# Normalising sixteen rows ahead in the attention, casting transfers in 4096-byte runs, and the routing steps spread anew

## The chip, the cores and the metric

The kernel runs on the 8 cores of one Trainium2 chip (trn2). Each core computes one of eight sequences, with no exchange between cores. The metric is the device time of the slowest core in microseconds.

## What is computed

One adaptive-LayerNorm block per core: a linear attention over 4096 tokens of width 1024, then a feed-forward in which every token takes a light network (width 512) and 1024 selected tokens also a heavy one (width 4096).

```python
mod = (silu(c) @ wmod).reshape(8, 6, 1, -1)           # sa, ca, ga, sb, cb, gb
h = layernorm(x) * (1 + ca) + sa
x = x + ga * attn(h)      # cumsum over tokens of exp(k1 h) * values, over cumsum of exp(k1 h)
h = layernorm(x) * (1 + cb) + sb
x = x + gb * ffn(h)
# ffn: light = gelu(rms_norm(h) @ w1 + b1) @ w2 + b2 for all tokens
#      s = h @ routing_token; scores = coor_descent(s, 1152, 50 iterations); top 1024 tokens
#      the selected tokens get heavy = the same with width 4096 added
```

## The kernel before, in words

The 4096 tokens are 32 chunks ("rows" in what follows) of 128 tokens. x stays in the on-chip memory for the whole kernel, one 1024-wide stretch per chunk (`xrow(T, c)`). Each engine has its own hand-written program, and semaphores order them; every engine works through its own program in order, and so does each queue of transfers. There is no planner: what stands first in an engine's program is done first.

**Attention** (101 to 455 us): one loop over 32 chunks on each engine. In chunk c ScalarE does: exponentials of the gates (`exps`, L496), the first normalisation of c+1 (`normed`, L482), the second variance of c-3 (`second_var`, L508), the heads of c-1 out of PSUM (`heads_out`, L526), the transposed row c+1 out of PSUM (`turned`, L489), and for later rows the squares and the sum of the first normalisation (`row_squares`, L474, of c+8; `row_sum`, L469, of c+9, so up to chunks 23 and 22). TensorE projects keys and values, makes running sums, and projects the output of c-1 (L1258). VectorE forms the gates (`gates`, L950 to L956), shares, weighted values, and adds the residual.

**Rows normalised ahead.** From chunk PRE_AT + 1 = 24 on, each attention chunk also normalises one row for the light network: `second_scale` and `second_shift` on VectorE (L1027, L1033, a buffer `h2`), `norm_sq` on ScalarE (L541), two small steps `inv_norm` on GpSimd (L379, L381), `norm_scale` on ScalarE (L552) into `outbf`, and a store of `outbf` to `d_h` in DRAM issued by SyncE (`spill`, L300). As there is one `outbf`, `norm_scale(n)` waits until the store of row n-1 has landed. In these chunks `second_var` comes after `turned`. NPRE = 8 rows go this way; the light loop reloads them (`reload`, L309). `second_rstd` (L514, L517) turns variances into factors, in two groups of 16 rows, at chunk 20 and at the end.

**Casting transfers.** Once all of x is loaded, GpSimd issues ten transfers from DRAM to DRAM that turn the weights from f32 into bf16: four each of 2048 KB (written) for hw1 and hw2, two of 1024 KB for lw1 and lw2 (L368 to L372). They are waited for at the end of the attention (light weights) and in the light loop. The stores to `d_h` are on another queue of the same 16 DMA engines.

**Light loop** (486 to 666 us): one slot per chunk. TensorE transposes row c+7, runs the second light matmul of c (`light_w2`) and a quarter of the first matmul of the next group of four (`light_w1`, L1334); ScalarE copies (L618), applies the GELU (L627) and does `norm_sq(c+9)` and `norm_scale(c+8)`; VectorE adds the result to x (L1124, L1126), scales and shifts row c+10 and works on the selection. SyncE stores y and spills rows from 8 on. The selection is a generator: 147 small steps (49 iterations of three: L667, L671, L674), of which 36 before the loop and two at each `pop(SLOT_POPS)`, eight a slot; then, from slot DIG_SLOT = 14 on, two further pieces a slot on VectorE and on TensorE: a search by eight digits, positions, and sixteen "hot" comparisons, ending in the list `goff` (L754) in slot 28. GpSimd issues the four loads of hw1 (L404), each behind an `inv_norm` and a wait for y stores, since they overwrite x.

**Heavy stage** (666 to 920 us): after the loop's last addition and with the gathered rows (L414), TensorE transposes them (L1382), VectorE scales them (L1143), and the heavy matmuls follow (L1393).

Of the kernel before, what the change touches and what calls it, by code (L numbers as in the profile page):

```python
# [10 lines left out]
AF = mybir.ActivationFunctionType  # L11
# [6 lines left out]
NCH = 32  # L18
# [3 lines left out]
NITER = 49  # L22
# [243 lines left out]
def sp_program(e, T, S):  # L266
# [51 lines left out]
    e.dma_start(T["lists"], T["c_lists"]).then_inc(S["jsh"], 16)  # L318
    e.dma_start(T["jsh"], T["c_jsh"]).then_inc(S["jsh"], 16)

    for n in range(4, NPRE):
        reload(n)
    for c in range(NCH):
        if NPRE <= c + 8 < NCH:
            spill(c + 8)
        if c >= 4:
            e.wait_ge(S[f"y{c % 4}"], 16 * (c // 4))
        e.wait_ge(S["l_xo"], c + 1)
        e.dma_start(T["y"][c * 128:(c + 1) * 128, :], xrow(T, c)).then_inc(S[f"y{c % 4}"], 16)
# [7 lines left out]
def pool_program(e, T, S):  # L337
# [27 lines left out]
    for k in range(NXS):  # L365
        e.wait_ge(S["x", k], 16 * (NCH // NXS))
    for p in range(4):
        e.dma_start(T["d_hw1"][p * 256:(p + 1) * 256, :], T["hw1"][p * 256:(p + 1) * 256, :]).then_inc(S["cast1"], 16)  # L368
    for p in range(4):
        e.dma_start(T["d_hw2"][p * 1024:(p + 1) * 1024, :], T["hw2"][p * 1024:(p + 1) * 1024, :]).then_inc(S["cast2"], 16)  # L370
    e.dma_start(T["d_lw1"], T["lw1"]).then_inc(S["cast2"], 16)
    e.dma_start(T["d_lw2"], T["lw2"]).then_inc(S["cast2"], 16)  # L372

    def inv_norm(n):
        j = n % 2
# [18 lines left out]
    e.dma_start(T["onesqb"], T["c_usq"][:, 0:128]).then_inc(S["usq"], 16)  # L394
    e.dma_start(T["usqb"], T["c_usq"][:, 128:256]).then_inc(S["usq"], 16)
    for n in range(NPRE, NCH):
        inv_norm(n)
        if n >= 14 and (n - 14) % 4 == 0:
            p = (n - 14) // 4
            if p < 4:  # L400
                for k in range(4):
                    e.wait_ge(S[f"y{k}"], 16 * (p + 1))
                e.wait_ge(S["cast1"], 64)
                e.dma_start(T["v_hw1b"][:, p * 8192:(p + 1) * 8192].rearrange("p (s o) -> p s o", s=8),  # L404
                            T["d_hw1"].rearrange("(s p) o -> p s o", p=128)[:, :, p * 1024:(p + 1) * 1024]).then_inc(S[f"hw1_{p}"], 16)
# [26 lines left out]
def act_program(e, T, S):  # L432
# [67 lines left out]
    def second_var(c):  # L500
        e.wait_ge(S["mean2"], c + 1)
        if c > 0:
            e.wait_ge(S["sq2"], c)
        if c == PRE_AT - 2:
            e.wait_ge(S["ln_sq"], NCH - NBN)
        if c >= PRE_AT - 2:
            e.wait_ge(S["n2"], min(c + 3 - PRE_AT, NPRE))
        e.activation(T["jkA"] if c < PRE_AT - 2 else T["jkB"], xrow(T, c), AF.Square, bias=T["nm"][:, c:c + 1],  # L508
                     accum_out=T["vc"][:, c:c + 1]).then_inc(S["sq2"], 1)

    def second_rstd(k):
        e.wait_ge(S["sq2"], 16 * k + 16)
        rs = T["rs2"][:, 16 * k: 16 * k + 16]
        e.activation(rs, T["vc"][:, 16 * k: 16 * k + 16], AF.Ln, scale=T["kcol"][:, 1:2],  # L514
                     bias=T["kcol"][:, 2:3]).then_inc(S["act"], act.up())
        e.wait_ge(S["act"], act.n)
        e.activation(rs, rs, AF.Exp, scale=T["kcol"][:, 3:4]).then_inc(S["rs2"], 1)  # L517
# [11 lines left out]
    def norm_sq(n):  # L529
        j = n % 2  # L530
        e.wait_ge(S["h2b"], n + 1)
        if n >= 2:
            e.wait_ge(S["kn_a"], n - 1)
        if n < NPRE:
            e.wait_ge(S["sq2"], PRE_AT + n - 2)
        if n >= NPRE:
            e.wait_ge(S[f"sp{n % 4}"], 16 * (n // 4))
            e.wait_ge(S["l_tp"], n - 3)
        tile = T["h2t"][j] if n >= NPRE else T["h2"]
        row = T["hl"][n % 4] if n >= NPRE else T["jkB"]  # L540
        e.activation(row, tile, AF.Square, scale=1.0 / 32.0,  # L541
                     accum_out=T["n2c"][:, j:j + 1]).then_inc(S["n2"], 1)
# [25 lines left out]
    for c in range(NCH):  # L568
        exps(c)
        if c in RSTD_AT:  # L570
            first_rstd(RSTD_AT[c])
        late = PRE_AT < c <= PRE_AT + NPRE
        if c + 1 < NCH:
            normed(c + 1)
        if late:
            norm_sq(c - PRE_AT - 1)
        elif c >= 3:
            second_var(c - 3)
        if c == 20:
            second_rstd(0)  # L580
        if c == 1:
            for half, bank in enumerate(("pX", "pCR")):
                e.wait_ge(S["ga_mm"], half + 1)
                e.copy(T["v_GAb"][:, half * 512:(half + 1) * 512], T[bank]).then_inc(S["ga_ev"], 1)
        if c > 0:
            heads_out(c - 1)
        if late:
            norm_scale(c - PRE_AT - 1)
        if c + 1 < NCH:
            turned(c + 1)  # L590
        if late:
# [8 lines left out]
    heads_out(NCH - 1)  # L600
    second_var(NCH - 2)
    second_var(NCH - 1)
    second_rstd(1)
    e.wait_ge(S["s1"], NCH)
    e.wait_ge(S["gbb"], 1)
    e.activation(T["GBb2"], T["h2x"], AF.Copy, scale=2.0).then_inc(S["gb_ev"], 1)
# [29 lines left out]
    light_gelu(0, 2)  # L636
    stage_h(5)
    light_gelu(0, 3)
    norm_sq(8)
    stage_h(6)  # L640
    for c in range(NCH):
        g, t = c // 4, c % 4
        if c + 7 < NCH:
            stage_h(c + 7)
        if c + 9 < NCH:
            norm_sq(c + 9)
        if c + 8 < NCH:
# [141 lines left out]

PRE_POPS = 36  # L790
SLOT_POPS = 2
DIG_SLOT = -(-(3 * NITER - PRE_POPS) // (4 * SLOT_POPS))
NSTEP = 3 * NITER


def dve_program(e, T, S, nc):
# [232 lines left out]
    def second_shift(n):  # L1029
        h = T["h2t"][n % 2] if n >= NPRE else T["h2"]  # L1030
        e.wait_ge(S["h2a"], n + 1)
        e.wait_ge(S["rs2"], n // 16 + 1)
        e.scalar_tensor_tensor(h, h, T["rs2"][:, n:n + 1], T["SBb"], ALU.mult, ALU.add).then_inc(S["h2b"], 1)  # L1033

    scored = 0
# [44 lines left out]
    residual_b(NCH - 2)  # L1080
    second_mean(NCH - 2)
    score(NCH - 2)
    second_scale(NPRE)
    second_shift(NPRE)
    residual_a(NCH - 1)
    residual_b(NCH - 1)
    second_mean(NCH - 1)
    score(NCH - 1)
    e.wait_ge(S["rs2"], 2)
    e.wait_ge(S["s1"], NCH)  # L1090
    e.tensor_tensor(T["s_sb"], T["s_sb"], T["rs2"], ALU.mult).then_inc(S["dve"], dve.up())
    e.wait_ge(S["dve"], dve.n)
# [20 lines left out]
    for s in range(4):  # L1113
        w = T["v_lw2b"][:, s * 1024:(s + 1) * 1024]
        e.tensor_tensor(w, w, T["GBb2"], ALU.mult).then_inc(S["lwf"], 1)
    second_scale(NPRE + 1)
    second_shift(NPRE + 1)
    pop(PRE_POPS)
    for c in range(NCH):
        xc = xrow(T, c)  # L1120
# [6 lines left out]
        pop(SLOT_POPS)  # L1127
        if DIG_SLOT <= c < DIG_SLOT + 16:
            next(routing, None)
        if c + 10 < NCH:  # L1130
            second_scale(c + 10)
            pop(SLOT_POPS)
            second_shift(c + 10)
            pop(SLOT_POPS)
        if DIG_SLOT <= c < DIG_SLOT + 16:
            assert not steps
            next(routing, None)
# [360 lines left out]
```

## Time and profile before

| | |
|---|---|
| median of three runs | 927.12 us (924.88 to 927.18) |
| profiled execution, first to last instruction | 920.3 us (slowest core; the cores range from 914.4 to 920.3) |
| TensorE busy | 754.1 us (82%) |
| VectorE busy | 504.9 us (55%) |
| ScalarE busy | 417.9 us (45%) |
| GpSimd busy | 86.5 us (9%) |
| attention, light loop, heavy stage, about | 354, 180, 254 us |
| casting transfers | 8 of 2048 KB and 2 of 1024 KB |

The profile is of one execution on the slowest core. Start times are in us from the first instruction, durations in us. PE is TensorE, DVE is VectorE, ACT is ScalarE, POOL is GpSimd, SP is SyncE; the number behind L is the line of the kernel. An engine's idle time before an instruction is put down to the one that ended it. In the views of the DMA queues, q0 carries what GpSimd issues and q1 what SyncE and ScalarE issue; a packet is one piece moved by one of the 16 DMA engines. The chain of work that ended last goes back from the last instruction, at each step to what released it.

### The profile page before, as it was taken

How to read it: one execution, taken by the hardware profiler on the slowest of the kernel's cores; microseconds unless marked ns; L12 is line 12 of the kernel's file. 1: busy time of each engine (PE TensorE's matmuls, PEld its weight loads, DVE VectorE, ACT ScalarE, POOL GpSimd, SP SyncE). 2: the span in 40 equal slices, each digit the busy share in tenths (PEclk: the TensorE clock that was granted, in tenths of full speed). 3: DMA queues.
4: the chain of work that ended last, by engine and by line, in shares of the span. 5: the costliest groups of instructions: out<-in, count | busy, mean ns of one | idle time of the engine just before them, and what ended most of it. 6: DMA issues, size and time to landing. Idle time of an engine off the chain costs nothing.

```text
span 920.3 us, 15239 instructions; the slowest of 8 cores (914.4 to 920.3 us)
## 1 busy us (share of the span) xinstructions
PE 754.1 (82%) x4600; PEld 374.6 (41%) x4674; DVE 504.9 (55%) x1361; ACT 417.9 (45%) x800; POOL 86.5 (9%) x144
## 2 busy tenths in 40 slices
PE   0745588989999999599668887779879999999995
PEld 0722244545555555244333333333334444444442
DVE  3336768777778779499877998884420011000010
ACT  1222147767878877377556666454014300143000
POOL 7021000010000000000101111111220000100001
PEclk9998699999999999799978999789979999999998
DMA  8999993269999999300512565343495011200112
GB/s 170 173 208 201 238 159 101 93 182 103 108 116 115 114 113 107 60 24 35 173 35 104 220 232 216 139 178 127 134 312 171 1 24 24 47 0 1 24 23 46
DMA packets 33201, 106.98 MB, mean 116 GB/s; under 512 B 5537, under 2 KB 5793, under 8 KB 32546
## 3 DMA queue, kind: packets, MB, share of 16 engines
q0 software_dynamic: 16800, 61.09, 40.4%
q1 hardware_dynamic: 16130, 44.90, 13.8%
q8 instruction: 40, 0.66, 0.3%
q14 instruction: 39, 0.32, 0.2%
q10 hardware_dynamic: 192, 0.02, 0.0%
HBM read 112.53 MB, written 48.23 MB: 175 GB/s over the span
## 4 chain that ended last, share of the span: by engine, by line
PE 61%; issue 12%; DVE 10%; DMA 8%; ACT 5%; POOL 1%; DVEq 1%; ACTq 0%; another core or an unknown queue 0%; POOLq 0%; SPq 0%
PE pX L1393 6%; PE pCR L1393 6%; PE pVA L1216 6%; PE pVB L1218 6%; PE pX L1258 5%; PE pCR L1258 5%; DMA WVb<-WV 5%; PE pVB L1409 3%; PE pCB L1409 3%; PE pCA L1408 3%; PE pVA L1408 3%; ACT ob L526 3%; DMA d_h<-ob 2%; PE pX L1334 1%; PE pT L1188 1%
## 5 line engine op out<-in xcount | busy, mean ns | idle before, releaser
L1218 PE MATMUL pVB<-WVb,hT 128*128 128x512 bf16 x256 | 99.9, 390 | 0.5 <-issue 0.3
L1216 PE MATMUL pVA<-WVb,hT 128*128 128x512 bf16 x252 | 98.5, 391 | 0.3 <-DVE big L1007 0.3
L1258 PE MATMUL pX<-OWb,ob 128*128 128x512 bf16 x256 | 62.1, 386 | 16.5 <-DVE OWb L904 15.9
L1393 PE MATMUL pX<-OWb,x 128*128 128x512 bf16 x248 | 61.2, 386 | 2.5 <-DVE OWb L1143 2.1
L1153 DVE TENSOR_TENSOR h<-pVA,Rb 128x512 f32<-128x512 f32 x4 | 2.8, 692 | 109.0 <-PE pVB L1411 109.0
L1258 PE MATMUL pCR<-OWb,ob 128*128 128x512 bf16 x256 | 61.7, 384 | 0.0
L1393 PE MATMUL pCR<-OWb,x 128*128 128x512 bf16 x252 | 60.8, 383 | 0.2
L655 ACT ACTIVATE WVb<-pX,hcol 128x512 bf16<-128x512 f32 x16 | 11.0, 687 | 101.1 <-PE pX L1393 101.1
L526 ACT ACTIVATE ob<-pX,bvF 128x128 bf16<-128x128 f32 x128 | 36.5, 367 | 27.1 <-PE pX L1244 27.1
L1258 PEld LDWEIGHTS pX<-OWb,ob 128*128 128x128 bf16 x256 | 25.1, 99 | 47.7 <-issue 18.6
L379 POOL TENSOR_SCALAR n2g<-n2c 128x1 f32<-128x1 f32 x32 | 7.0, 220 | 384.2 <-ACT big L541 226.9
L962 DVE SCALAR_TENSOR_TENSOR big<-x,nm,Rb 128x1024 bf16<-128x1024 f32 x32 | 40.8, 1276 | 0.6 <-DVE nm L944 0.4
L618 ACT COPY OWb<-pT 128x1024 bf16<-128x1024 bf16 x32 | 32.3, 1011 | 18.9 <-PE pT L1322 15.9
L482 ACT ACTIVATE hbf<-x,nb,rs 128x1024 bf16<-128x1024 f32 x32 | 39.6, 1239 | 0.7 <-DVE nb L861 0.5
L1393 PEld LDWEIGHTS pX<-OWb,x 128*128 128x128 bf16 x256 | 25.2, 99 | 33.0 <-issue 4.0
L1143 DVE TENSOR_TENSOR OWb<-pT,hcol 128x1024 bf16<-128x1024 bf16 x4 | 4.9, 1219 | 60.9 <-PE pT L1382 60.9
L1258 PEld LDWEIGHTS pCR<-OWb,ob 128*128 128x128 bf16 x256 | 25.4, 99 | 31.4 <-issue 2.2
L1393 PEld LDWEIGHTS pCR<-OWb,x 128*128 128x128 bf16 x256 | 25.3, 99 | 31.2 <-issue 1.7
L1216 PEld LDWEIGHTS pVA<-WVb,hT 128*128 128x128 bf16 x256 | 25.4, 99 | 29.4 <-issue 3.1
L526 ACT ACTIVATE ob<-pCR,bvF 128x128 bf16<-128x128 f32 x128 | 37.0, 397 | 0.0
L1218 PEld LDWEIGHTS pVB<-WVb,hT 128*128 128x128 bf16 x256 | 25.6, 100 | 27.8 <-issue 2.7
L1334 PE MATMUL pX<-OWb,WVb 128*128 128x512 bf16 x127 | 35.3, 427 | 1.9 <-ACT OWb L618 1.7
(339 smaller groups left out, 1793.1 us busy)
## 6 DMA issues: line engine op xcount, KB each, us to landing
x<-x_in SPq DMA_DIRECT2D x32, 512.0 KB, 12.6
d_hw<-hw POOLq DMA_DIRECT2D x8, 2048.0 KB, 89.2
y<-x SPq DMA_DIRECT2D x32, 512.0 KB, 3.1
x<-d_hw POOLq DMA_DIRECT2D x8, 2048.0 KB, 14.7
x<-wmod POOLq DMA_DIRECT2D x24, 512.0 KB, 51.5
d_h<-ob SPq DMA_DIRECT2D x20, 256.0 KB, 2.2
WVb<-WV POOLq DMA_DIRECT2D x4, 512.0 KB, 41.7
OWb<-OW POOLq DMA_DIRECT2D x4, 512.0 KB, 67.2
```

Source lines behind the costliest of these rows:

```text
L482: e.activation(T["hbf"], xrow(T, c), AF.Identity, bias=T["nb1"][:, c:c + 1], scale=T["rs1"][:, c:c + 1]).then_inc(S["hn"], 1)
L526: e.activation(T["outT"][:, b * 128:(b + 1) * 128], bank[:, (b % 4) * 128:(b % 4 + 1) * 128], AF.Identity, bias=T["bvF"][:, b:b + 1]).then ...
L618: e.copy(T["hTg"][g % 2].rearrange("p (k n) -> p k n", k=8)[:, :, t * 128:(t + 1) * 128], T["pT"].rearrange("p (k n) -> p k n", k=8)).then ...
L655: e.activation(T["gTh"][b], T["w1ps"][b % 2], AF.Gelu, bias=T["hb1c"][:, b:b + 1]).then_inc(S["h_gel"], 1)
L962: e.scalar_tensor_tensor(T["jkD"], xrow(T, c), T["nm"][:, c:c + 1], T["Rb"], ALU.add, ALU.mult, accum_out=T["s_sb"][:, c:c + 1]).then_inc( ...
L1216: e.matmul(T["pVA"], T["hT"][:, j * 128:(j + 1) * 128], T["WVb"][:, j * 1024: j * 1024 + 512], start=(j == 0), stop=(j == 7))
L1218: m = e.matmul(T["pVB"], T["hT"][:, j * 128:(j + 1) * 128], T["WVb"][:, j * 1024 + 512: (j + 1) * 1024], start=(j == 0), stop=(j == 7))
L1258: m = e.matmul(T[bank], T["outT"][:, j * 128:(j + 1) * 128], T["OWb"][:, j * 1024 + half * 512: j * 1024 + half * 512 + 512], start=(j == ...
L1334: m = e.matmul(T["w1ps"][b % 2], T["v_lw1b"][:, j * 512 + b * 128: j * 512 + (b + 1) * 128], T["hTg"][g % 2][:, j * 512:(j + 1) * 512], st ...
L1393: m = e.matmul(T["w1ps"][b % 2], T["v_hw1b"][:, at: at + 128], T["hTg"][j][:, s * 512:(s + 1) * 512], start=(s == 0), stop=(s == 7))
L1408: e.matmul(pa, lhs, T["v_hw2b"][:, b * 1024: b * 1024 + 512], start=(b == 0), stop=False)
L1409: e.matmul(pb, lhs, T["v_hw2b"][:, b * 1024 + 512:(b + 1) * 1024], start=(b == 0), stop=False)
```

## The change

NPRE goes from 8 to 16 and PRE_AT from 23 to 15: rows 0 to 15 are normalised in chunks 16 to 31 of the attention, and the light loop normalises rows 16 to 31 only. Rows 8 and 9 are thus no longer handled between the two loops. Variances become factors in three groups (rows 0 to 7 at chunk 12, 8 to 15 at chunk 20, the rest at the end). All casting transfers get a largest run of 4096 bytes. Reloads of rows 8 to 15 join the light loop's stores. The loads of hw1 stand ahead of `inv_norm` of rows 16, 20, 24 and 28 in place of behind that of 14, 18, 22 and 26. In slots 0 to 5 of the light loop VectorE takes twelve selection steps, as nothing is normalised there; DIG_SLOT becomes 11. Waits are added where two writers now share a scratch buffer on ScalarE.

```diff
@@ -27,8 +27,11 @@
 NEARLY = 17
 
 NXS = 8
-NPRE = 8
-PRE_AT = 23
+NPRE = 16
+PRE_AT = 15
+CAST_RUN = 4096
+RS2_GROUPS = ((0, 8), (8, 16), (16, 32))
+RS2_AT = {12: 0, 20: 1}
 NBN = 12
 NGRP = NCH // 4
 
@@ -251,6 +254,10 @@
     T["lb1c"], T["hb1c"] = T["hcol"][:, 16:20], T["hcol"][:, 20:52]
 
 
+def rs2_group(n):
+    return [k for k, (lo, hi) in enumerate(RS2_GROUPS) if lo <= n < hi][0]
+
+
 def xrow(T, c):
     return T["x"][:, c * STR: c * STR + 1024]
 
@@ -318,9 +325,11 @@
     e.dma_start(T["lists"], T["c_lists"]).then_inc(S["jsh"], 16)
     e.dma_start(T["jsh"], T["c_jsh"]).then_inc(S["jsh"], 16)
 
-    for n in range(4, NPRE):
+    for n in range(4, 10):
         reload(n)
     for c in range(NCH):
+        if 10 <= c + 10 < NPRE:
+            reload(c + 10)
         if NPRE <= c + 8 < NCH:
             spill(c + 8)
         if c >= 4:
@@ -365,11 +374,11 @@
     for k in range(NXS):
         e.wait_ge(S["x", k], 16 * (NCH // NXS))
     for p in range(4):
-        e.dma_start(T["d_hw1"][p * 256:(p + 1) * 256, :], T["hw1"][p * 256:(p + 1) * 256, :]).then_inc(S["cast1"], 16)
+        e.dma_start(T["d_hw1"][p * 256:(p + 1) * 256, :], T["hw1"][p * 256:(p + 1) * 256, :], max_dma_last_dim=CAST_RUN).then_inc(S["cast1"], 16)
     for p in range(4):
-        e.dma_start(T["d_hw2"][p * 1024:(p + 1) * 1024, :], T["hw2"][p * 1024:(p + 1) * 1024, :]).then_inc(S["cast2"], 16)
-    e.dma_start(T["d_lw1"], T["lw1"]).then_inc(S["cast2"], 16)
-    e.dma_start(T["d_lw2"], T["lw2"]).then_inc(S["cast2"], 16)
+        e.dma_start(T["d_hw2"][p * 1024:(p + 1) * 1024, :], T["hw2"][p * 1024:(p + 1) * 1024, :], max_dma_last_dim=CAST_RUN).then_inc(S["cast2"], 16)
+    e.dma_start(T["d_lw1"], T["lw1"], max_dma_last_dim=CAST_RUN).then_inc(S["cast2"], 16)
+    e.dma_start(T["d_lw2"], T["lw2"], max_dma_last_dim=CAST_RUN).then_inc(S["cast2"], 16)
 
     def inv_norm(n):
         j = n % 2
@@ -394,15 +403,14 @@
     e.dma_start(T["onesqb"], T["c_usq"][:, 0:128]).then_inc(S["usq"], 16)
     e.dma_start(T["usqb"], T["c_usq"][:, 128:256]).then_inc(S["usq"], 16)
     for n in range(NPRE, NCH):
+        if (n - 14) % 4 == 2:
+            p = (n - 16) // 4
+            for k in range(4):
+                e.wait_ge(S[f"y{k}"], 16 * (p + 1))
+            e.wait_ge(S["cast1"], 64)
+            e.dma_start(T["v_hw1b"][:, p * 8192:(p + 1) * 8192].rearrange("p (s o) -> p s o", s=8),
+                        T["d_hw1"].rearrange("(s p) o -> p s o", p=128)[:, :, p * 1024:(p + 1) * 1024]).then_inc(S[f"hw1_{p}"], 16)
         inv_norm(n)
-        if n >= 14 and (n - 14) % 4 == 0:
-            p = (n - 14) // 4
-            if p < 4:
-                for k in range(4):
-                    e.wait_ge(S[f"y{k}"], 16 * (p + 1))
-                e.wait_ge(S["cast1"], 64)
-                e.dma_start(T["v_hw1b"][:, p * 8192:(p + 1) * 8192].rearrange("p (s o) -> p s o", s=8),
-                            T["d_hw1"].rearrange("(s p) o -> p s o", p=128)[:, :, p * 1024:(p + 1) * 1024]).then_inc(S[f"hw1_{p}"], 16)
     e.wait_ge(S["hh"], NCH)
     e.dma_start(T["hb2b"], T["hb2"]).then_inc(S["hb2"], 16)
 
@@ -471,6 +479,8 @@
     def row_squares(n):
         e.wait_ge(S["ln_mu"], n + 1 - NBN)
         e.wait_ge(S["ln_sum"], n + 1 - NBN)
+        if n - 8 > PRE_AT:
+            e.wait_ge(S["sq2"], n - 10)
         e.activation(T["jkB"], xrow(T, n), AF.Square, bias=T["nmu"][:, n:n + 1],
                      accum_out=T["ssq"][:, n:n + 1]).then_inc(S["ln_sq"], 1)
 
@@ -501,17 +511,16 @@
         e.wait_ge(S["mean2"], c + 1)
         if c > 0:
             e.wait_ge(S["sq2"], c)
-        if c == PRE_AT - 2:
-            e.wait_ge(S["ln_sq"], NCH - NBN)
         if c >= PRE_AT - 2:
             e.wait_ge(S["n2"], min(c + 3 - PRE_AT, NPRE))
         e.activation(T["jkA"] if c < PRE_AT - 2 else T["jkB"], xrow(T, c), AF.Square, bias=T["nm"][:, c:c + 1],
                      accum_out=T["vc"][:, c:c + 1]).then_inc(S["sq2"], 1)
 
     def second_rstd(k):
-        e.wait_ge(S["sq2"], 16 * k + 16)
-        rs = T["rs2"][:, 16 * k: 16 * k + 16]
-        e.activation(rs, T["vc"][:, 16 * k: 16 * k + 16], AF.Ln, scale=T["kcol"][:, 1:2],
+        lo, hi = RS2_GROUPS[k]
+        e.wait_ge(S["sq2"], hi)
+        rs = T["rs2"][:, lo:hi]
+        e.activation(rs, T["vc"][:, lo:hi], AF.Ln, scale=T["kcol"][:, 1:2],
                      bias=T["kcol"][:, 2:3]).then_inc(S["act"], act.up())
         e.wait_ge(S["act"], act.n)
         e.activation(rs, rs, AF.Exp, scale=T["kcol"][:, 3:4]).then_inc(S["rs2"], 1)
@@ -532,7 +541,12 @@
         if n >= 2:
             e.wait_ge(S["kn_a"], n - 1)
         if n < NPRE:
-            e.wait_ge(S["sq2"], PRE_AT + n - 2)
+            c = PRE_AT + n + 1
+            e.wait_ge(S["sq2"], c - 3)
+            if c + 8 < NCH:
+                e.wait_ge(S["ln_sum"], c + 9 - NBN)
+            else:
+                e.wait_ge(S["ln_sq"], NCH - NBN)
         if n >= NPRE:
             e.wait_ge(S[f"sp{n % 4}"], 16 * (n // 4))
             e.wait_ge(S["l_tp"], n - 3)
@@ -576,8 +590,8 @@
             norm_sq(c - PRE_AT - 1)
         elif c >= 3:
             second_var(c - 3)
-        if c == 20:
-            second_rstd(0)
+        if c in RS2_AT:
+            second_rstd(RS2_AT[c])
         if c == 1:
             for half, bank in enumerate(("pX", "pCR")):
                 e.wait_ge(S["ga_mm"], half + 1)
@@ -600,7 +614,7 @@
     heads_out(NCH - 1)
     second_var(NCH - 2)
     second_var(NCH - 1)
-    second_rstd(1)
+    second_rstd(2)
     e.wait_ge(S["s1"], NCH)
     e.wait_ge(S["gbb"], 1)
     e.activation(T["GBb2"], T["h2x"], AF.Copy, scale=2.0).then_inc(S["gb_ev"], 1)
@@ -636,15 +650,14 @@
     light_gelu(0, 2)
     stage_h(5)
     light_gelu(0, 3)
-    norm_sq(8)
     stage_h(6)
     for c in range(NCH):
         g, t = c // 4, c % 4
         if c + 7 < NCH:
             stage_h(c + 7)
-        if c + 9 < NCH:
+        if NPRE <= c + 9 < NCH:
             norm_sq(c + 9)
-        if c + 8 < NCH:
+        if NPRE <= c + 8 < NCH:
             norm_scale(c + 8)
         if g + 1 < NGRP:
             light_gelu(g + 1, t)
@@ -789,7 +802,8 @@
 
 PRE_POPS = 36
 SLOT_POPS = 2
-DIG_SLOT = -(-(3 * NITER - PRE_POPS) // (4 * SLOT_POPS))
+FAST = NPRE - 10
+DIG_SLOT = FAST - (-(3 * NITER - PRE_POPS - 6 * FAST * SLOT_POPS) // (4 * SLOT_POPS))
 NSTEP = 3 * NITER
 
 
@@ -1029,7 +1043,7 @@
     def second_shift(n):
         h = T["h2t"][n % 2] if n >= NPRE else T["h2"]
         e.wait_ge(S["h2a"], n + 1)
-        e.wait_ge(S["rs2"], n // 16 + 1)
+        e.wait_ge(S["rs2"], rs2_group(n) + 1)
         e.scalar_tensor_tensor(h, h, T["rs2"][:, n:n + 1], T["SBb"], ALU.mult, ALU.add).then_inc(S["h2b"], 1)
 
     scored = 0
@@ -1080,13 +1094,11 @@
     residual_b(NCH - 2)
     second_mean(NCH - 2)
     score(NCH - 2)
-    second_scale(NPRE)
-    second_shift(NPRE)
     residual_a(NCH - 1)
     residual_b(NCH - 1)
     second_mean(NCH - 1)
     score(NCH - 1)
-    e.wait_ge(S["rs2"], 2)
+    e.wait_ge(S["rs2"], len(RS2_GROUPS))
     e.wait_ge(S["s1"], NCH)
     e.tensor_tensor(T["s_sb"], T["s_sb"], T["rs2"], ALU.mult).then_inc(S["dve"], dve.up())
     e.wait_ge(S["dve"], dve.n)
@@ -1113,8 +1125,6 @@
     for s in range(4):
         w = T["v_lw2b"][:, s * 1024:(s + 1) * 1024]
         e.tensor_tensor(w, w, T["GBb2"], ALU.mult).then_inc(S["lwf"], 1)
-    second_scale(NPRE + 1)
-    second_shift(NPRE + 1)
     pop(PRE_POPS)
     for c in range(NCH):
         xc = xrow(T, c)
@@ -1127,11 +1137,13 @@
         pop(SLOT_POPS)
         if DIG_SLOT <= c < DIG_SLOT + 16:
             next(routing, None)
-        if c + 10 < NCH:
+        if NPRE <= c + 10 < NCH:
             second_scale(c + 10)
             pop(SLOT_POPS)
             second_shift(c + 10)
             pop(SLOT_POPS)
+        else:
+            pop(4 * SLOT_POPS)
         if DIG_SLOT <= c < DIG_SLOT + 16:
             assert not steps
             next(routing, None)
```

## Rows read from the trace of the kernel before

**Rows 1.** Busy time by stretch (us, busy and instructions of each engine, PEclk, DMA share, GB/s).

```profile
205.00:352.00 147.00, 139.25 (x1027) 76.86 (x1040) 116.85 (x353) 117.04 (x266) 3.73 (x8) 1.00 1.00 112
...
486.00:568.00 82.00, 67.43 (x361) 28.63 (x367) 74.26 (x242) 50.91 (x68) 13.13 (x29) 0.98 0.51 187
```

**Rows 2.** Chain of work that ended last, attention: start us, us, what.

```profile
205.18 1.73 PE pX L1258 x8
...
346.78 1.73 PE pX L1258 x8
...
358.79 20.10 DMA d_h<-ob
```

**Rows 3.** Timeline of ScalarE, attention: start us, us, what [idle before <-releaser].

```profile
337.83 1.22 ACT L474 ACTIVATE big<-x,nmu 128x1024 bf16<-128x1024 f32 x1
...
339.29 1.06 ACT L469 ACTIVATE big<-x 128x1024 bf16<-128x1024 f32 x1
...
362.58 0.22 ACT L496 ACTIVATE crbf<-kk 128x16 bf16<-128x16 f32 x1 [1.86 <-DVE kk L954]
...
378.97 1.15 ACT L552 ACTIVATE ob<-h,knc 128x1024 bf16<-128x1024 f32 x1 [10.76 <-DMA d_h<-ob]
...
396.13 0.22 ACT L496 ACTIVATE crbf<-kk 128x16 bf16<-128x16 f32 x1 [1.81 <-DVE kk L954]
...
438.88 0.22 ACT L496 ACTIVATE crbf<-kk 128x16 bf16<-128x16 f32 x1 [2.13 <-DVE kk L954]
```

**Rows 4.** DMA queues, 372 to 374 us: packets, MB, share of 16 engines.

```profile
q0 software_dynamic: 8, 0.26, 70.0%
q1 hardware_dynamic: 8, 0.02, 2.4%
```

**Rows 5.** DMA queues, 100 to 112 us.

```profile
q0 software_dynamic: 518, 1.00, 55.0%
q1 hardware_dynamic: 521, 1.90, 48.7%
```

**Rows 6.** GpSimd's next work after the casts; last cast (L372), issue to landing.

```profile
355.39 0.24 POOL L379 TENSOR_SCALAR n2g<-n2c 128x1 f32<-128x1 f32 x1 [146.66 <-ACT big L541]
...
DMA to landing us min/median/max: 170.4/170.4/170.4
```

**Rows 7.** Chain of work that ended last, start of the light loop.

```profile
479.23 1.14 ACT hbf L541 x2
```

**Rows 8.** Timeline of VectorE, light loop: selection steps, then slots 0, 1, 14, 21, 22.

```profile
478.84 0.33 DVE L667 TENSOR_SCALAR_CACHE_REDUCE p1s<-p1s,K123f 32x128 f32<-32x128 f32 x1
...
479.91 0.33 DVE L667 TENSOR_SCALAR_CACHE_REDUCE p1s<-p1s,K123f 32x128 f32<-32x128 f32 x1
...
485.72 0.69 DVE L1124 TENSOR_TENSOR x<-x,pVA 128x512 f32<-128x512 f32 x1 [4.86 <-PE pVB L1350]
...
492.20 0.69 DVE L1124 TENSOR_TENSOR x<-x,pCA 128x512 f32<-128x512 f32 x1 [0.61 <-PE pCB L1350]
...
567.60 0.67 DVE L1124 TENSOR_TENSOR x<-x,pVA 128x512 f32<-128x512 f32 x1
...
623.52 0.69 DVE L1124 TENSOR_TENSOR x<-x,pCA 128x512 f32<-128x512 f32 x1 [2.05 <-PE pCB L1350]
...
628.56 0.69 DVE L1124 TENSOR_TENSOR x<-x,pVA 128x512 f32<-128x512 f32 x1 [0.43 <-PE pVB L1350]
```

**Rows 9.** Timeline of VectorE, end of the light loop: list, last addition, last scaling.

```profile
659.13 0.17 DVE L754 SCALAR_TENSOR_TENSOR p2s<-pTOT,p2s 128x8 int32<-128x8 f32 x1
...
665.41 0.68 DVE L1126 TENSOR_TENSOR x<-x,pCB 128x512 f32<-128x512 f32 x1
...
673.93 1.23 DVE L1143 TENSOR_TENSOR OWb<-pTOT,hcol 128x1024 bf16<-128x1024 bf16 x1 [0.50 <-PE pTOT L1382]
```

**Rows 10.** Timeline of TensorE: first gathered rows' transposition, first heavy matmuls.

```profile
667.03 1.01 PE L1382 MATMUL pT<-idb,hbf 128*128 128x128 bf16 x8 [2.33 <-DMA hbf<-d_h,p2s]
...
675.88 3.19 PE L1393 MATMUL pX<-OWb,x 128*128 128x512 bf16 x7 [2.05 <-DVE OWb L1143]
```

## Prediction

> **What bounds the kernel now.** I read the busy time by stage first, then the chain of work that ended last, then each engine's timeline around the places that the diff touches. In the steady part of the attention TensorE is busy 139 of 147 us at full clock, and the chain passes through its output projection once per chunk of 128 rows: from the chunk at 205.18 to the one at 346.78 us there are 14 periods of 10.11 us [rows 1, 2]. From chunk 24 on, when rows are also normalised ahead, the start of ScalarE's exponentials moves from 396.13 (chunk 27) to 438.88 (chunk 31), 10.69 us a chunk, and each time ScalarE sits idle 1.8 to 2.1 us before it, waiting for VectorE's gates [rows 3]. So VectorE sets these chunks, and ScalarE has about 1.9 us to spare.
>
> Between them lies one large hole. The store of row 0 to d_h is issued at 358.79 and lands 20.1 us later; ScalarE waits 10.76 us for it before it scales row 1, because both use one buffer [rows 2, 3]. Chunks 25 and 26 take 396.13 - 362.58 = 33.55 us in place of 21.4: the hole costs 12.2 us, the slow restart of TensorE included. The cause stands in the queues: GpSimd has issued the weight casts by 208.7 us (355.39 less 146.66), and the last lands 170.4 us after its issue, near 378.6 [rows 6], and in 372 to 374 us their queue and the store's sent 8 packets each, the casts' of 0.26 MB / 8 = 33 KB and the store's of 2 KB [rows 4]. They take turns one for one, and a cast packet holds an engine 0.70 x 16 x 2 / 8 = 2.8 us there.
>
> In the light loop (one slot per chunk) VectorE is busy 74 of 82 us up to slot 14 [rows 1]; slots 1 to 13 take (567.60 - 492.20) / 13 = 5.80 us. Slots 14 to 20, with the digits of the selection, take 55.92 us together, slot 21 takes 5.04 [rows 8]. The list of selected rows is ready at 659.3, the loop's last addition ends at 666.1, and the heavy matmuls start at 675.88, after four scalings of gathered rows, the last at 673.93 [rows 9, 10].
>
> **The change, part by part.** (1) Sixteen rows ahead. Normalising now runs in chunks 16 to 31, not 24 to 31. Chunks 24 to 31 keep their content. In chunks 16 to 22 it meets ScalarE's sums and squares for the first normalisation, which chunks 24 and later don't have: 339.29 - 337.83 = 1.46 us for the squares, 1.06 us and the read of its accumulator, 1.15 in all, for the sum [rows 3]. Of these 2.61 us ScalarE's idle time takes in 1.9, so a chunk becomes 10.69 - 1.9 + 2.61 = 11.40 us: ScalarE is late next, its exponentials wait behind its own queue, and TensorE's key sums, the shares on VectorE and the heads wait behind them. Against 10.11 that is 1.29 x 7 = 9.0 us. Chunk 23 has only the squares, which fit; it is already slow today. The bounds for seven chunks are 10.69 (all absorbed, +4.1 us) and 12.2 (none absorbed, a wait between second variance and squares on top, +14.6); 11.40 is nearest to the rows that I have. The third group of variances adds one logarithm and exponential on two chunks with first statistics: 0.4 us where ScalarE is the bound (chunk 20), nothing at chunk 12. Moved rows cost GpSimd nothing, as it does the same small steps earlier.
>
> (2) Casts in 4096-byte runs. With f32 read and bf16 written a run writes 2 KB, so 18.9 MB (nine times 2048 KB) become some 9,200 pieces. GpSimd then stands idle 146.66 us behind them [rows 6], now until chunk 16, some 65 us; even several us more of issue per transfer are covered. If the cover were gone, row 0's norm would be late by what is over. The casting queue already sent 2 KB packets beside the x loads in 100 to 112 us: 518 against 521 of the other queue, 55% of 16 x 12 us for 1.00 MB, 0.20 us each [rows 5]. In today's casts 2 KB cost 2.8 / 16 = 0.18 us at the end, when they thin out, and 170 x 16 / 9,200 = 0.30 us on average [rows 4, 6]. So I take 0.3 us a piece and a duration of 170 us unchanged (bounds 115 and 240 us; they are first needed at the end of the attention, near 440). A store has 8 packets per engine; taking turns with pieces of 0.3 us it waits 8 x 0.3 = 2.4 us where it now waits for packets of 33 KB, and lands after about 5 us. The next row is scaled one chunk later, so it may take some 9.9 us. Hence the hole closes: -12.2 us (bounds: -12.2, and a gain lost if it lands later). This is also what makes stores from chunk 16 on, inside the casts, possible at all. Attention together: -12.2 + 9.0 + 0.4 = -2.8 us.
>
> The Trainium skill speaks against this step: by its page DMA: Bandwidth & Descriptors, section Queues, rings and completion order, an engine drains a whole packet, typically 9 to 17 descriptors, from one queue before it turns to the next. Were that so here, small descriptors would again queue some 30 KB ahead of each turn and nothing would be gained; the trace disagrees so far, with 518 to 521 and 8 to 8.
>
> (3) Start of the light loop. Rows 8 and 9 are no longer squared on ScalarE amid the first transpositions; the chain shows one such step of 1.14 us [rows 7]. -1.1 us (bounds 0 and -2.3, both rows). VectorE's steps for the two rows lie before 4.86 us of its idle time, so they give nothing [rows 8]. The reloads of rows 8 to 15 from d_h replace the normalising; they are issued three slots ahead of their transposition, and nothing is late if they land within 15 us.
>
> (4) Slots 0 to 5 have twelve selection steps and no normalising. Three steps alone take 479.91 - 478.84 = 1.07 us; twelve 4.28, with two additions of 0.69 us 5.66 at most. The floor is TensorE's pace, as slot 21 shows it, 5.04. I take 5.3, for slots 1 to 5; slot 0 stays at 492.20 - 485.72 = 6.48. Slots 6 to 10 stay at 5.80, the digits move unchanged to slots 11 to 17 (55.92), and slots 18 to 21 are like today's 21: 5.04 each. 6.48 + 26.5 + 29.0 + 55.92 + 20.2 = 138.1 against 628.56 - 485.72 = 142.8: -4.7 us (bounds -1.5, if digit slots beside weight loads get longer, and -6.5).
>
> (5) The list is ready in slot 25, not 28. Gathers and the loads of the second heavy weights go out earlier on GpSimd, beside the y stores. After the last addition at 666.1 the first transposition (1.01 us) and four scalings of 1.23 us follow without waits, 672.0, and 0.7 us to the matmul: 672.7 against 675.88, -3.2 us [rows 9, 10] (bounds 0, if the y stores slow the gathers, and -4). Moving the loads of the first heavy weights on GpSimd's queue only gives them a later slot to wait in; they are needed after 670.
>
> Sum: -2.8 - 1.1 - 4.7 - 3.2 = -11.8 us. The profiled execution's span of 920.3 becomes 908.5. The median of the runs lies 6.8 us above that span (927.12), so 915.3. With every bound at its bad end the sum is -12.2 + 15.0 - 0 - 1.5 - 0 = +1.3, at its good end -12.2 + 4.1 - 2.3 - 6.5 - 4 = -20.9.
>
> **The rivals.** (a) The stores still hold ScalarE. Place: the wait for the previous row's store, chunks 17 and on, while the casts run. Price: landing time minus 9.9 us, once per chunk. At 12 us about nine chunks lose 2.1 each, +19, 934. If the runs change nothing (the option has no effect, or an engine takes many descriptors a turn), a store lands after 20 us as now, a chunk takes about 21.4, and from 288 to 378 us some five chunks each lose 10.7: the hole is paid five times over once, -11.8 + 12.2 + 53 = +53, 980. It decides at 9.9 us of landing, or, with 8 packets and 2 us for a quiet store, at about 1 us per turn. For it: today's 20.1 us. Against it: 0.2 us packets taking turns in [rows 5]. (b) ScalarE costs more, the loop gives less: chunks of 12 us (+4.2), the early slots and the tail half of the above (-4 in place of -7.9): 923.5. (c) Casts in small pieces take over 240 us, so the light weights come late: each further 10 us of casting costs 10; at 260 us, 935. Against it stands 0.20 us a piece. (d) ScalarE absorbs more, VectorE stays the bound at 10.69: 910, and with full gains in the loop 906.
>
> **How the numbers follow.** Forecast 60%, (d) 10%, (b) 16%, (a) 10%, (c) 4%. The likeliest gives 915.3; its own range is 910 to 921. (b) and (d) widen that to 905 and 925; (a) and (c) stay outside. About 0.3% (2.8 us) is what a measurement here can tell from no change: below 924.3 lie forecast, (d) and two thirds of (b), 0.81; within 0.3% the rest of (b), 0.05; slower (a) and (c), 0.14.
>
> **What would show it.** Stores to d_h landing near 5 us from 276 us on, in turns with cast packets of 2 KB; no wait of ScalarE for d_h; seven chunks near 11.4 us with ScalarE's exponentials no longer idle before; casts still near 170 us; slots 1 to 5 near 5.3; the list ready three slots before the loop's end, heavy matmuls some 6.6 us after the last addition. A wait for d_h in several chunks, or a gap ahead of the light weights' load, would make it wrong.

## The result and the profile after

The changed kernel takes 934.8 us (median of 4 runs, 932.3 to 936.4) against 926.0 of the kernel before: ratio 1.0089, 95% interval 1.0063 to 1.0115. It was to be 11.8 us faster and is 8.8 us slower. The profiled execution spans 934.6 us on its slowest core, core 4; the kernel before spans 920.3 on core 0.

Where the time went shows best in stretches between events that both kernels have. Each number is the median over the eight cores of one profiled execution, read from each core's timelines: the start of ScalarE's exponentials of chunks 16, 24 and 31, the first and last addition of the light loop on VectorE, the first heavy matmul, the end.

| stretch, us | before | after | difference | predicted |
|---|---|---|---|---|
| start to chunk 16 | 270.4 | 274.0 | +3.6 | 0 |
| chunks 16 to 23 | 81.6 | 111.9 | +30.3 | +9.4 |
| chunks 24 to 30 | 84.3 | 74.4 | -9.9 | -12.2 |
| chunk 31 to the loop's first addition | 46.8 | 45.0 | -1.8 | -1.1 |
| light loop | 179.6 | 174.8 | -4.8 | -4.7 |
| last addition to first heavy matmul | 9.0 | 6.2 | -2.8 | -3.2 |
| heavy stage | 244.5 | 243.0 | -1.5 | 0 |

One stretch is wrong, chunks 16 to 23, and it outweighs all the others. The differences add up to +13.1 us, not 8.8: this is one execution, and its late start into chunk 16 is not there when the kernel is run again (e5 below). The profile shows the loss in the chain of work that ended last: shares of the span by line, the heaviest first, of the changed kernel.

```profile
DMA d_h<-ob 9%; PE pX L1405 6%; PE pCR L1405 6%; DMA WVb<-WV 5%; PE pVA L1228 3%; PE pVB L1230 3%; PE pCB L1421 3%; PE pVB L1421 3%; PE pX L1270 3%; PE pVA L1420 3%; PE pCR L1270 3%; PE pCA L1420 3%; DVE p1s L680 1%; PE pT L1200 1%; ACT ob L535 1%
```

The stores of the rows normalised ahead hold 9% of the chain, 83 us in six pieces of 12.2 to 15.1 us, where it held a single piece of 20.1 us before [rows 2]. The timeline of ScalarE, core 4 (start us, us, what, idle before and its releaser), answers to [rows 3]; L506 starts a chunk, L566 scales a row ahead into the one output buffer:

```profile
278.23 0.22 ACT L506 ACTIVATE crbf<-kk 128x16 bf16<-128x16 f32 x1 [1.45 <-DVE kk L968]
...
289.48 0.20 ACT L506 ACTIVATE crbf<-kk 128x16 bf16<-128x16 f32 x1
...
300.11 1.15 ACT L566 ACTIVATE ob<-h,knc 128x1024 bf16<-128x1024 f32 x1 [5.01 <-DMA d_h<-ob]
...
305.83 0.20 ACT L506 ACTIVATE crbf<-kk 128x16 bf16<-128x16 f32 x1
...
374.46 1.15 ACT L566 ACTIVATE ob<-h,knc 128x1024 bf16<-128x1024 f32 x1 [4.82 <-DMA d_h<-ob]
...
380.18 0.20 ACT L506 ACTIVATE crbf<-kk 128x16 bf16<-128x16 f32 x1
```

Chunk 16 takes 289.48 - 278.23 = 11.25 us, close to the 11.40 of the forecast, with no idle time before the next exponentials. Chunk 17 takes 16.35, and chunks 17 to 22 (380.18 - 289.48) / 6 = 15.1 on average: in each, ScalarE waits for the store of the row before, six times and 21.1 us in all. The queues during the store that is issued at 285.00 (packets, MB, share of 16 engines, 285 to 300 us) answer to [rows 4]:

```profile
q0 software_dynamic: 717, 1.44, 92.8%
q1 hardware_dynamic: 144, 0.26, 5.2%
```

The store has 128 packets of data and 16 for its semaphore. While they go, 717 cast pieces pass, five for each, not one. So this store lands after 15 us, and the chunk left it 300.11 - 5.01 - 285.00 = 10.1. Over all cores the first six stores land after 10.9 to 15.7 us. The casts themselves take the time that was assumed: the last one lands 177.7 us after its issue at 215.2, at 392.9.

```profile
L381 POOL DMA_DIRECT2D d_lw<-lw x1: 647/647/647, 215.2 to 215.2; - x1
...
DMA to landing us min/median/max: 177.7/177.7/177.7
```

The gains are there. In VectorE's timeline, which answers to [rows 8, 9], slot 0 begins at 511.26, slot 6 at 542.13 and slot 11 at 571.06; the list (L767) is ready in slot 25, and the four scalings (L1155) follow the last addition (L1136) almost without a wait:

```profile
511.26 0.69 DVE L1134 TENSOR_TENSOR x<-x,pVA 128x512 f32<-128x512 f32 x1 [5.94 <-PE pVB L1362]
...
516.34 0.69 DVE L1134 TENSOR_TENSOR x<-x,pCA 128x512 f32<-128x512 f32 x1
...
542.13 0.69 DVE L1134 TENSOR_TENSOR x<-x,pVA 128x512 f32<-128x512 f32 x1
...
571.06 0.67 DVE L1134 TENSOR_TENSOR x<-x,pCA 128x512 f32<-128x512 f32 x1
...
663.91 0.17 DVE L767 SCALAR_TENSOR_TENSOR p2s<-pTOT,p2s 128x8 int32<-128x8 f32 x1
...
683.72 0.68 DVE L1136 TENSOR_TENSOR x<-x,pCB 128x512 f32<-128x512 f32 x1
685.48 1.22 DVE L1155 TENSOR_TENSOR OWb<-pT,hcol 128x1024 bf16<-128x1024 bf16 x1 [1.08 <-PE pT L1394]
...
689.11 1.22 DVE L1155 TENSOR_TENSOR OWb<-pTOT,hcol 128x1024 bf16<-128x1024 bf16 x1
```

Slots 0 to 5 take 30.87 / 6 = 5.15 us each, slots 6 to 10 28.93 / 5 = 5.79. The first heavy matmul starts at 690.58, 6.2 us after the last addition.

### The profile page after: what moved, and what is told of

It is laid out like the page before. It is cut to its first block, busy times and chain, and to the rows that moved or that the text cites. A ratio compares the mean times of both kernels' runs of the same rounds, so it can differ in the third digit from the quotient of the medians.

```text
span 934.6 us, 15298 instructions; the slowest of 8 cores (925.8 to 934.6 us)
## 1 busy us (share of the span) xinstructions
PE 757.2 (81%) x4600; PEld 375.3 (40%) x4674; DVE 506.0 (54%) x1361; ACT 418.0 (45%) x802; POOL 89.3 (10%) x144
## 3 DMA queue, kind: packets, MB, share of 16 engines
q1 hardware_dynamic: 17282, 47.00, 14.1%
## 4 chain that ended last, share of the span: by engine, by line
PE 48%; DVE 17%; DMA 14%; issue 13%; ACT 4%; POOL 1%; another core or an unknown queue 1%; DVEq 1%; ACTq 0%; POOLq 0%; SPq 0%
DMA d_h<-ob 9%; PE pX L1405 6%; PE pCR L1405 6%; DMA WVb<-WV 5%; PE pVA L1228 3%; PE pVB L1230 3%; PE pCB L1421 3%; PE pVB L1421 3%; PE pX L1270 3%; PE pVA L1420 3%; PE pCR L1270 3%; PE pCA L1420 3%; DVE p1s L680 1%; PE pT L1200 1%; ACT ob L535 1%
## 5 line engine op out<-in xcount | busy, mean ns | idle before, releaser
L1230 PE MATMUL pVB<-WVb,hT 128*128 128x512 bf16 x256 | 103.2, 403 | 0.5 <-issue 0.3
L1228 PE MATMUL pVA<-WVb,hT 128*128 128x512 bf16 x252 | 101.7, 404 | 0.3 <-DVE big L1021 0.3
L1041 DVE SCALAR_TENSOR_TENSOR h<-x,nm,CB1b 128x1024 f32<-128x1024 f32 x24 | 30.8, 1283 | 23.4 <-ACT ob L566 22.6
L1405 PEld LDWEIGHTS pX<-OWb,x 128*128 128x128 bf16 x256 | 25.2, 99 | 33.0 <-issue 3.9
L1155 DVE TENSOR_TENSOR OWb<-pT,hcol 128x1024 bf16<-128x1024 bf16 x4 | 4.9, 1222 | 60.1 <-PE pT L1394 60.0
```

Source lines behind the costliest of these rows:

```text
L1041: e.scalar_tensor_tensor(h, xrow(T, n), T["nm"][:, n:n + 1], T["CB1b"], ALU.add, ALU.mult).then_inc(S["h2a"], 1)
L1228: e.matmul(T["pVA"], T["hT"][:, j * 128:(j + 1) * 128], T["WVb"][:, j * 1024: j * 1024 + 512], start=(j == 0), stop=(j == 7))
L1230: m = e.matmul(T["pVB"], T["hT"][:, j * 128:(j + 1) * 128], T["WVb"][:, j * 1024 + 512: (j + 1) * 1024], start=(j == 0), stop=(j == 7))
L1405: m = e.matmul(T["w1ps"][b % 2], T["v_hw1b"][:, at: at + 128], T["hTg"][j][:, s * 512:(s + 1) * 512], start=(s == 0), stop=(s == 7))
```

## The experiments

Two questions: does the length of the cast runs set the landing of a store (theory A) or the load on DRAM alone (B); and are the waits for `d_h` the whole loss, or are the chunks long for another reason? In theory A an engine serves the two queues in turns, and a "turn" below is what it lets pass of the casts between two packets of the store. Each ratio is to the kernel before on the same chip, whose median there was 921.2 us for e1 to e4, 920.7 for e5 to e8 and 926.9 for e9 to e12. So times of different groups are compared by their ratios.

**The runs alone.** e1 takes the short runs out of the changed kernel, e2 puts them into the kernel before.

```diff
-CAST_RUN = 4096
+CAST_RUN = 65536
```

> The changed kernel with the casting runs back at their old length (largest run 65536 bytes). Theory A, a store to d_h lands late because each turn of the engine lets one cast packet go first: with packets of 33 KB a store lands after about 20 us as in the kernel before, ScalarE waits about 10 us in each of some five chunks, 50 us in place of 21, and the time is about 960 us. Theory B, the landing is set by the load on DRAM while casts run and the length of the runs matters little: 13 to 15 us to landing, waits of 20 to 25 us in all, 935 us.

977.4 us, ratio to the kernel before 1.0612 (1.0589 to 1.0635). ScalarE's timeline, core 0, has two waits of 30 us and a last one of 3.4 as the casts end:

```profile
318.29 1.15 ACT L566 ACTIVATE ob<-h,knc 128x1024 bf16<-128x1024 f32 x1 [30.38 <-DMA d_h<-ob]
...
360.60 1.15 ACT L566 ACTIVATE ob<-h,knc 128x1024 bf16<-128x1024 f32 x1 [30.74 <-DMA d_h<-ob]
```

The time is nearer to A's 960 than to B's 935, but 17 us above A's, and the landing is not A's 20 us. It is 41 us, twice that of [rows 2]: there the store landed at 378.9, just behind the last cast (about 378.6, [rows 6]), so the end of the casts had set it free. With 2 us for a quiet store that is (41 - 2) / 8 = 4.9 us a turn, one large packet each.

> The kernel before with casts in 4096-byte runs and nothing else. Theory A: the one wait for a store falls from about 10.8 us to 4 or 5, landing from 20 to about 15, and the time by 6 to 8 us to about 919. Theory B: the wait stays near 8 to 11 us and the time at 926. Casts should take 170 to 178 us in either case.

913.6 against 921.2 us, ratio 0.9916 (0.9898 to 0.9933). On core 0 the wait falls to 4.67 us, and chunks 25 and 26 take 390.53 - 363.30 = 27.2 in place of the 33.55 of [rows 3]:

```profile
363.30 0.21 ACT L497 ACTIVATE crbf<-kk 128x16 bf16<-128x16 f32 x1 [1.86 <-DVE kk L955]
...
373.76 1.15 ACT L553 ACTIVATE ob<-h,knc 128x1024 bf16<-128x1024 f32 x1 [4.67 <-DMA d_h<-ob]
...
390.53 0.22 ACT L497 ACTIVATE crbf<-kk 128x16 bf16<-128x16 f32 x1 [1.82 <-DVE kk L955]
```

In e1 and in e2 the length of the runs sets the landing, which is A's point against B; A's sizes came out in e2 alone. By themselves the short runs are a gain of 7.6 us, and they do not close the hole.

**The wait alone.** e3 gives the changed kernel a second output buffer, e4 the kernel before. The outputs of ScalarE's sums and squares, which nobody reads, go to an 8-bit scratch to make room; beside that:

```diff
     def norm_scale(n):
-        if 1 <= n < NPRE:
-            e.wait_ge(S[f"sp{(n - 1) % 4}"], 16 * ((n - 1) // 4 + 1))
+        if 2 <= n < NPRE:
+            e.wait_ge(S[f"sp{(n - 2) % 4}"], 16 * ((n - 2) // 4 + 1))
-        row = T["hl"][n % 4] if n >= NPRE else T["outbf"]
+        row = T["hl"][n % 4] if n >= NPRE else T[("outb2", "outbf")[n % 2]]
```

> The changed kernel with a second output buffer for the rows normalised ahead, so that row n waits for the store of row n-2 in place of n-1 (the thrown-away outputs of ScalarE's sums and squares go to an 8-bit scratch to make room). Theory, the waits for d_h are the whole loss of the attention: all waits vanish as a store now has some 21 us, chunks 17 to 22 fall from 15.1 to 11.3 us, and the time to about 912, 14 below the kernel before. Rival, the chunks are long for another reason that the casts or ScalarE's extra work bring: chunks stay above 13 us and the time above 925.

908.2 against 921.2 us, ratio 0.9858 (0.984 to 0.9875). No wait for `d_h` is left; the stores still take up to 14.4 us, on core 0. Its ScalarE, from one chunk to the next:

```profile
293.70 0.20 ACT L507 ACTIVATE crbf<-kk 128x16 bf16<-128x16 f32 x1
...
299.16 1.20 ACT L567 ACTIVATE big<-h,knc 128x1024 bf16<-128x1024 f32 x1
...
302.49 1.15 ACT L485 ACTIVATE jk<-x,st 128x1024 fp8e5<-128x1024 f32 x1
...
303.88 1.06 ACT L478 ACTIVATE jk<-x 128x1024 fp8e5<-128x1024 f32 x1
...
304.93 0.20 ACT L507 ACTIVATE crbf<-kk 128x16 bf16<-128x16 f32 x1
```

304.93 - 293.70 = 11.23 us, squares and sum (L485, L478) at its end and the next exponentials at once behind them. Chunks 16 to 23 fall from 111.9 to 89.4 us, by 22.5, and the waits were 20.4 (both medians over the cores). The waits are thus nearly the whole loss, 20.4 of 22.5; what is left of the stretch above the kernel before, 89.4 - 81.6 = 7.8 us, fits ScalarE's extra work, as it has no idle time before the exponentials. The 8-bit scratch is part of this edit and was not tried alone; a chunk that waits for no store takes 11.25 us without it (chunk 16 above) and 11.23 with it.

> The kernel before with the second output buffer alone. If its hole near 358 us costs the 12 us read from the trace: 914 us and no wait for d_h. If TensorE or the casts are late there anyway: 920 or more.

911.7 against 921.2 us, ratio 0.9886 (0.9864 to 0.9907): 9.5 us. Chunks 24 to 30 take 74.4 us in place of 84.3. The waits of the kernel before differ by core, 5.3 to 10.8 us, and the core shown ahead of the prediction had the longest.

**How the length of a run sets the landing.** e5 is the changed kernel again; e6 and e7 differ from it by the number alone.

```diff
-CAST_RUN = 4096
+CAST_RUN = 16384     (e6)
+CAST_RUN = 2048      (e7)
```

> The changed kernel once more, for its stretches on the chip that the next ones share: waits for d_h of about 21 us, chunks 17 to 22 near 15 us, 0.8 to 1.1% above the kernel before. Its first record also began chunk 16 some 5 us later than the kernel before; if that belongs to the change it is there again, if it was chance it is gone.

Ratio 1.0079 (1.0048 to 1.0109), waits of 17.2 us (median over the cores, forecast 21), chunk 16 at 270.7: the late start of the first record is not there again, so it was chance.

> The changed kernel with casting runs of 16384 bytes (8 KB written, about 1.2 us a piece by bytes). Theory A1, one piece per turn of the engine whatever its size: the piece of 2 KB should then have given landings of 5 us and did not, so A1 says 8 x 1.2 + 2 = 12 us here only if a turn also has a fixed part of 1.5 us: then 20 us. Theory A2, a turn lets some four to six small pieces pass (about 10 KB) but one large one: about 12 us to landing, waits like those of 4096 or less, 925 to 935. Theory A3, always four to six pieces: 45 us to landing, over 965.

949.3 us, ratio 1.0301 (1.0205 to 1.0397), waits of 6.2 to 8.9 us in five chunks on core 0, landing 18.9. Of the theories only A1 with its fixed part gives such a landing, 20 us; A2's 12 us and A3's 45 missed.

> The changed kernel with casting runs of 2048 bytes (1 KB written, 0.15 us a piece by bytes, 18,400 pieces). A fixed number of pieces per turn: landings of 14 fall to about 8 us, below the 9.9 that a chunk leaves, waits near none, about 912. A fixed time or a fixed number of bytes per turn: 14 us again, about 934. If so many pieces fill GpSimd's queue, its issue of the casts takes tens of us in place of 7, and row 0 is late beside it; if small pieces are slow in themselves, the casts last over 200 us.

971.3 us, ratio 1.0566 (1.0479 to 1.0653): worse than with 4096, and the landing of 17.7 us is neither of the 8 and 14 that were expected. The queues during one store, from its issue to the end of ScalarE's wait for it, on core 0, runs of 65536, 16384, 4096 and 2048 bytes in this order (e1, e6, the changed kernel, e7):

```profile
q0 software_dynamic: 168, 4.33, 96.7%
q1 hardware_dynamic: 144, 0.26, 1.9%
```

```profile
q0 software_dynamic: 261, 2.01, 96.8%
q1 hardware_dynamic: 144, 0.26, 4.1%
```

```profile
q0 software_dynamic: 714, 1.43, 95.1%
q1 hardware_dynamic: 144, 0.26, 5.7%
```

```profile
q0 software_dynamic: 1654, 1.68, 97.0%
q1 hardware_dynamic: 144, 0.26, 4.4%
```

| largest run, bytes | landing, us | cast pieces per store packet | cast KB per store packet | casts, GB/s |
|---|---|---|---|---|
| 65536 | 40.5 | 168 / 144 = 1.2 | 30 | 107 |
| 16384 | 19.0 | 1.8 | 14 | 106 |
| 4096 | 14.1 | 5.0 | 10 | 102 |
| 2048 | 17.8 | 11.5 | 12 | 94 |

Both queues' packets include the small ones that signal the end. The casts nearly keep their rate down to 4096, and a store lands when the bytes let past it have gone. With the longest runs about one packet passes at a time; small ones pass several at a time, and among these four lengths the KB per store packet are lowest at 4096, 10. None of e6's three theories fits the counts: pieces per turn are neither one (A1) nor a fixed number (A3), and A2's 10 KB meet 14 in e6. e7 shows a second cost, in GpSimd's timeline on core 0, which answers to [rows 6]:

```profile
207.56 3.03 POOL L379 DMA_DIRECT2D d_hw<-hw  x3
291.36 1.01 POOL L379 DMA_DIRECT2D d_hw<-hw  x1 [80.77 <-issue]
...
293.88 0.27 POOL L388 TENSOR_SCALAR n2g<-n2c 128x1 f32<-128x1 f32 x1
```

After seven transfers of 2048 pieces GpSimd stands for 80.8 us before it issues the eighth. A full queue, which the expectation named, would do that; the trace shows the stop and not its cause. The norm of row 0 waits behind that, and chunk 16 takes 27.8 us in place of 11.25.

**What the sixteen rows are worth.** e8 and e10 are the kernel before with both cures, e9 is e3 again, e11 has twelve rows, e12 joins two buffers with long runs.

```diff
-NPRE = 16
-PRE_AT = 15
+NPRE = 12
+PRE_AT = 19
```

> The kernel before with the second buffer and casts in 4096-byte runs, so that it differs from the changed kernel with two buffers in the sixteen rows, the variance groups and the spread of routing steps alone. By the stretches of the two-buffer kernels: the same attention as the kernel before with two buffers, 911 to 912. The sixteen rows cost 8 us in the attention and give back 2 at the start of the light loop, 5.5 in it and 3.5 behind it: the kernel with sixteen rows should be 2 to 4 us faster than this one.

> The changed kernel with two buffers (sixteen rows, 4096-byte runs) once more, beside the two that follow. Its own stretches say: attention chunks 16 to 31 cost 7.7 us more than with eight rows, the start of the light loop 2.4 less, the loop 5.7 less, the way to the heavy matmuls 3.0 less, so 3.4 us faster than the eight-row kernel. The whole times of the first look say nothing of that (908.2 against 907.6, on different chips). If the stretches hold, 904 to 908 and 2 to 4 us ahead; if they are paid back elsewhere, a tie.

> The kernel before with two buffers and 4096-byte runs once more: eight rows. 2 to 4 us above the kernel with sixteen, if those stretches are all; equal, if not.

> Twelve rows ahead from chunk 20 (NPRE 12, PRE_AT 19), two buffers, 4096-byte runs. ScalarE is then overloaded in three chunks in place of seven: 4 x 1.1 us = 4.4 less in the attention. The light loop has two slots with twelve steps in place of six, and the list is ready one slot earlier than in the kernel before: some 3.5 to 4 us of the loop's gain are lost, and little of the tail's. So within 1 us of sixteen rows.

> Sixteen rows and two buffers, but the casting runs at 65536 bytes. If a late store only has to fit into two chunks (21 us), landings of 41 us still hold ScalarE: the store queue moves one row per 40 us while the casts run, so a second buffer saves about one chunk, 11 us, of the 65 us of waits: about 960. If a second buffer alone were the cure: 912.

| kernel (two buffers) | time, us | ratio to before, 95% interval |
|---|---|---|
| e8, eight rows, 4096 (before 920.7) | 907.6 | 0.9851 (0.9779 to 0.9922) |
| e10, eight rows, 4096 (before 926.9) | 912.4 | 0.9846 (0.9822 to 0.9869) |
| e11, twelve rows, 4096 | 911.1 | 0.9822 (0.9799 to 0.9844) |
| e9, sixteen rows, 4096 | 911.0 | 0.9826 (0.9807 to 0.9844) |
| e12, sixteen rows, 65536 | 970.7 | 1.0461 (1.0434 to 1.0489) |

By stretches sixteen rows cost 7.8 us (89.4 - 81.6) and give back 1.9, 4.9 and 3.0 (start, loop, tail; e9 against e10), 2.0 us in all. The medians of e9 and e10 differ by 1.4, and their intervals overlap; e3 and e8, the same two kernels on two other chips, have ratios of 0.9858 and 0.9851. So 2 us, the low end of what was expected, is what the stretches say, and no whole time confirms it. Twelve rows cost 85.7 - 81.6 = 4.1 and give back 2.2 in the loop (177.4 us) and all of the tail (6.2 us, as with sixteen). All kernels with two buffers and short runs lie 13 to 16 us under the kernel before, and which number of rows is best is not shown: eight rows reach 13.1 and 14.5 us, so nearly all of the gain is the store. e12 shows that two buffers don't replace the short runs: on core 0 the first wait falls from 30.4 us (e1) to 25.2, and 57 us of 65 are left; the expectation had 11 us saved, 8 were.

```profile
326.37 1.15 ACT L567 ACTIVATE big<-h,knc 128x1024 bf16<-128x1024 f32 x1 [25.15 <-DMA d_h<-big]
...
360.07 1.15 ACT L567 ACTIVATE ob<-h,knc 128x1024 bf16<-128x1024 f32 x1 [21.84 <-DMA d_h<-ob]
```

## Why the prediction was wrong

**The step that failed** is in part (2): "taking turns with pieces of 0.3 us it waits 8 x 0.3 = 2.4 us ... and lands after about 5 us ... Hence the hole closes". The piece of 0.3 us was right (15 us x 16 x 0.93 / 717 = 0.31); one piece per turn was not. There were five, so 8 x 5 x 0.31 = 12.4 us and 2 for a quiet store, 14.4, where the forecast had 5. Against the 9.9 that decide, six to eight chunks a core lose 20.4 us together (median over the cores), a term that the sum put at nothing. I had carried over two observations: the turn of 33 KB packets [rows 4] and that of small packets beside loads of x [rows 5]. The second is of other transfers, loads into the on-chip memory, and did not hold for single stores to DRAM beside casts to DRAM. Why these differ is still open; no kernel tried it. The hole of chunks 25 and 26 is gone, but not for the reason given: by then the casts are near their end (392.9 on core 4), and the stores of rows 9 to 14 land after 2.0 to 2.2 us (core 0).

**The rival** (a) names what happened, with its place, its point of decision and its sign. That its price of 934 meets the measured 934.8 is luck: it had nine chunks lose 2.1 us each at a landing of 12 us, and seven lost 2.9 each at a landing of 13.3 (medians over the cores). It had 10%. The Trainium skill, page DMA: Bandwidth & Descriptors, section Queues, rings and completion order, says that an engine drains several descriptors from one queue before it turns. The trace now agrees in kind: 5.0 pieces with 4096-byte runs, 11.5 with 2048, though only the second lies in its typical 9 to 17. With 65536-byte runs the count is 1.2, against the page, and there the measurement decides. The 30 KB ahead of each turn that the prediction worked out from the page were 10. The prediction set that rule aside on [rows 4, 5]; for 4096-byte runs it pointed the right way.

**The size of the hole**, 12.2 us, held for the core shown; over all cores it is 9.9, and e4 puts it at 9.5. That the landing of 20.1 us was cut short by the end of the casts was not seen, though the prediction has both times, 358.79 + 20.1 = 378.9 and 378.6; in the middle of the casts it is 41 (e1). So the 20 us that rival (a) took for unchanged runs, and its 980, were worked out from the wrong place.

**ScalarE as the bound** in chunks 16 to 22: forecast 11.40 us a chunk and 9.4 in all, measured 11.23 and 7.8 (e3). The sum was 0.17 us a chunk too high; 0.07 of it is the squares, 303.88 - 302.49 = 1.39 in place of 1.46. Chunk 16 of the changed kernel shows it without any store, 11.25. The upper bound of 12.2 is not what its words say: with nothing absorbed a chunk is 10.69 + 2.61 = 13.3, and neither was reached.

**Start of the loop** -1.1, measured -1.8: between one squaring (1.14) and both (2.3). **Loop** -4.7, measured -4.8: the fit is partly luck, as errors cancel. Slot 0 was to stay at 6.48 and took 5.08, so slots 0 to 5 took 30.9 us in place of 33.0; slots 6 to 21 took 106.4 in place of 105.1; and the slots before 22 took 142.0 in the median core of the kernel before, not the 142.8 of the core shown. **Tail** -3.2, measured -2.8. The casts' duration (170, measured 177.7) and GpSimd's cover (row 0's step still finds it idle for 65.2 us) came out. Without any wait for a store, that is with two buffers, the changed kernel is 13.0 us (e3) and 15.9 us (e9) faster than the one before, 1 to 4 us more than the sum of -11.8; the stretches of e9, medians over the cores, add up to -11.7, and the rest is not explained.

## What to carry to other kernels

Before work that stores to DRAM is moved to where a bulk transfer runs, read how long a store takes in the middle of that transfer, not at its end, and compare it with the time until its buffer is needed again. A second buffer for such a store and shorter runs in the bulk transfer are two cures, and here the first was worth little without the second once all stores lay inside the casts. One-for-one turns seen between two kinds of transfer need not hold for two others: count packets of both queues during one transfer of the kind in question.

## What the runs showed of the hardware

Cutting the casts' runs from 65536 to 4096 bytes cut a store's landing from 40.5 to 14.1 us at nearly the same rate of the casts (107 and 102 GB/s); cutting them to 2048 raised it to 17.8, with 11.5 pieces, 12 KB in place of 10, passing per store packet, at 94 GB/s. With the casts done, the stores of rows 1 to 6 of the kernel before land after 2.0 to 2.3 us (core 0). GpSimd's issue of a casting transfer costs 0.50 to 0.55 us with long runs, 0.62 to 0.79 with 4096 and 0.75 to 1.06 with 2048 (core 0), and with 2048 it stood for 80.8 us before the eighth.
